# Gate and up by Strassen's algorithm over 1024 tokens, activations through DRAM, down with k outermost: one change to a four-layer kernel on one Trainium2 core

## The chip, the cores and the metric

The kernel runs on one core of a Trainium2 chip. Its time is device microseconds, the median of three runs. TensorE (PE) does the matrix products; VectorE (DVE), ScalarE (ACT) and GpSimd (POOL) do the rest; SyncE (SP) issues most transfers, POOL and ACT some. A product reads its operands from SBUF and adds up in PSUM, eight banks of 128 x 512 words.

## The reference

`x` is (32, 64, 1024): 32 batches, 64 tokens each, 1024 channels at the gate and up layer. Cut to what matters:

```python
x = x + einsum('bct,bcd->bdt', x, W0[cond])                    # a 64x64 block per batch
gate = x @ W_gate.T + 0.5 * lora(x, A_gate, B_gate)            # F = 2752, rank 16, LoRA chosen per batch
up   = x @ W_up.T   + 0.5 * lora(x, A_up, B_up)
act  = silu(gate) * up
x = x + act @ W_down.T + 0.5 * lora(act, A_down, B_down)
x = x + masked_long_convolution(x)                             # S4D kernel rows K, y = K * x + D x, length mask
x = x + einsum('bct,bcd->bdt', x, W3[subj]) + bias
```

All is float32. A large product a @ b is done as hi(a) @ hi(b) + hi(a) @ lo(b) + lo(a) @ hi(b), where hi is the value rounded to the short format of the fast matmul and lo the remainder: three matmuls for each block of 128 x 128 weights.

## The kernel before

The 2048 tokens are four chunks of 512 (eight batches each), taken one after another. For each chunk:

- The first layer: x and 64 x 64 weight pairs (`wbd`), four pairs a chunk, into PSUM (L755). ScalarE copies out the high part `xhi` (L621), VectorE forms the low part `xlo` (L1217). Both stay in SBUF for the chunk.
- Weights come in units. SP loads a unit into `raw` (two buffers), ScalarE makes `whi` (`hi`, L637, L610, L674), VectorE makes `wlo` (`lo`, L1129, L1236, L1273), TensorE uses both (`products`, L727 to L731). A unit's buffer is loaded again when its low part is done; its halves are written again when TensorE has done with them.
- Two units give the LoRA's A products. Then `width_block` (L784) runs over 21 blocks of 128 columns of F: a gate half into PSUM bank 0 and an up half into bank 1, each 8 x 3 matmuls of 128 x 128 by 512 tokens and four of 256 tokens for LoRA B (`lora_b`, L775). ScalarE applies Silu to the gate (L643), VectorE multiplies with up (L1181) and splits the activation into `act_hi` and `act_lo`, which stay in SBUF for the whole chunk. A last half block of 64 gate and 64 up columns (the rests) follows.
- Down: eight output blocks `lb`, each over all 22 blocks of F (k innermost), two units each (`down_a`, `down_b`), two PSUM banks in turn. `residual` (L1191) adds `xhi` and `xlo` and ACT stores the result to `x1_dram`; chunk 3 stays in SBUF.
- POOL gathers each batch's LoRA weights from the tables into DRAM tensors in the order of batches (`bgu_of`, `agu_of`, `ad_of`, `bd_of`), from which SP then loads whole units.

The S4D kernel rows are made on VectorE and ScalarE between the blocks of chunk 0, with one step on TensorE (`s4d_kernel`, L741). After chunk 3 comes the tail: 64 convolutions and the last layer. Every engine works through its own list in program order; semaphores count what others have done. SP, POOL and ACT issue their transfers in the order of their own lists.

```python
for k in range(first, first + nblk):
    for n, (wt, r) in enumerate(((whi, r_hi), (whi, r_lo), (wlo, r_hi))):
        ins = pe.matmul(bank, wt[:, w, k, :], r(k), start=start and k == first and n == 0,
                        stop=stop and k == first + nblk - 1 and n == 2)
```

## Time and profile before

| | |
|---|---|
| median of 3 runs | 1829.92 us (1829.58 to 1830.3) |
| span of the profiled execution | 1830.0 us |
| its own time | the span; it lies within the three runs |
| PE busy | 1795.7 us, 98% |
| DVE busy | 841.9 us, 46% |
| ACT busy | 534.5 us, 29% |
| POOL busy | 182.8 us, 10% |
| moved by DMA | 261.98 MB, mean 143 GB/s |

The profile is of one execution. Busy time counts instructions of an engine; its idle time is put down to the event that ended it. Matmuls overlap one another, so their mean duration (388 ns for 512 columns) is longer than their spacing. PEld is the loading of weights, which overlaps matmuls. PEclk is the clock that TensorE was granted, as a share of full speed.

### The profile page before, as it was taken

What the parts mean: (1) busy time and instruction counts of PE and PEld (TensorE: products, weight loads), DVE (VectorE), ACT (ScalarE), POOL (GpSimd) and SP (SyncE); (2) the same over time, 40 slices, a digit from 0 to 9 for tenths busy, and PEclk for the clock granted to TensorE, in tenths of its full rate; (3) what the DMA queues carried; (4) which work ended last, traced back from release to release, by engine and by line L of the source; (5) the groups of instructions that cost most, each with busy time, mean ns of one, the idle gap of its engine ahead of it and who ended that gap; (6) DMA issues with size and microseconds to landing.
All of it is one profiled execution on the core that took longest, in us unless ns stands there. A gap on an engine that the chain in (4) does not pass through costs nothing.

```text
span 1830.0 us, 27921 instructions
## 1 busy us (share of the span) xinstructions
PE 1795.7 (98%) x9336; PEld 1540.6 (84%) x9336; DVE 841.9 (46%) x1074; ACT 534.5 (29%) x646; POOL 182.8 (10%) x311
## 2 busy tenths in 40 slices
PE   5999999999999999999999999999999999999998
PEld 5888888888888888888888888888888888879997
DVE  3867433334344334334433344335434344328887
ACT  2342222112222222112222222113222222126665
POOL 4400442000000000000000000003400000003230
PEclk8999999999999999999999999999999999999999
DMA  6533777432333335333333335333333336346764
GB/s 211 161 101 120 259 257 236 149 120 93 113 103 113 115 106 172 124 115 104 106 115 114 103 113 175 120 109 112 119 113 104 115 110 210 104 157 237 240 195 184
DMA packets 124096, 261.98 MB, mean 143 GB/s; under 512 B 27046, under 2 KB 62342, under 8 KB 123686
## 3 DMA queue, kind: packets, MB, share of 16 engines
q1 hardware_dynamic: 108726, 231.46, 38.9%
q0 software_dynamic: 10992, 23.31, 3.9%
q10 hardware_dynamic: 4352, 6.88, 1.0%
q8 instruction: 13, 0.21, 0.0%
q14 instruction: 13, 0.11, 0.0%
HBM read 246.61 MB, written 38.57 MB: 156 GB/s over the span
## 4 chain that ended last, share of the span: by engine, by line
PE 95%; DVE 2%; issue 1%; DMA 1%; POOLq 0%; ACT 0%; POOL 0%; SPq 0%; DVEq 0%
PE ps L731 77%; PE ps L779 5%; PE ps L883 5%; PE ps L880 3%; PE ps L912 1%; PE ps L755 1%; PE ps L813 1%; PE ps L816 1%; PE ps L841 1%; PE ps L897 1%; DMA bgu_of_batches<-in_bgu 0%; DVE wlo L1131 0%; DVE u_hl L1309 0%; DMA raw<-bgu_of_batches 0%; PE ps L741 0%
## 5 line engine op out<-in xcount | busy, mean ns | idle before, releaser
L731 PE MATMUL ps<-xhi,whi 128*128 128x512 f32 (+1 forms) x1440 | 559.4, 388 | 10.0 <-DVE wlo L1131 9.3
L731 PE MATMUL ps<-xlo,whi 128*128 128x512 f32 (+1 forms) x1440 | 557.7, 387 | 0.0
L731 PE MATMUL ps<-xhi,wlo 128*128 128x512 f32 (+1 forms) x1440 | 555.7, 386 | 0.0
L1236 DVE TENSOR_TENSOR wlo<-raw,whi 128x1280 fp32r<-128x1280 f32 x160 | 239.9, 1500 | 292.4 <-ACT whi L637 292.2
L731 PEld LDWEIGHTS ps<-xhi,whi 128*128 128x128 f32 x1440 | 272.8, 189 | 61.2 <-issue 7.7
L731 PEld LDWEIGHTS ps<-xhi,wlo 128*128 128x128 f32 x1440 | 272.2, 189 | 55.4
L637 ACT ACTIVATE whi<-raw 128x1280 fp32r<-128x1280 f32 x168 | 214.1, 1274 | 350.1 <-PE ps L779 327.6
L731 PEld LDWEIGHTS ps<-xlo,whi 128*128 128x128 f32 x1440 | 272.9, 190 | 47.3
L731 PE MATMUL ps<-act_hi,whi 128*128 128x512 f32 x672 | 262.5, 391 | 0.0
L731 PE MATMUL ps<-act_lo,whi 128*128 128x512 f32 x672 | 262.2, 390 | 0.0
L731 PE MATMUL ps<-act_hi,wlo 128*128 128x512 f32 x672 | 261.8, 390 | 0.0
L1181 DVE TENSOR_TENSOR act<-silu,ps 128x512 f32<-128x512 f32 x88 | 60.5, 688 | 225.4 <-PE ps L779 225.3
L643 ACT ACTIVATE silu<-ps 128x512 f32<-128x512 f32 x84 | 50.5, 601 | 388.7 <-PE ps L779 388.7
L674 ACT ACTIVATE whi<-raw 128x1536 fp32r<-128x1536 f32 x48 | 71.5, 1490 | 273.6 <-PE ps L731 133.9
L731 PEld LDWEIGHTS ps<-act_hi,wlo 128*128 128x128 f32 x672 | 126.2, 188 | 26.4
L731 PEld LDWEIGHTS ps<-act_hi,whi 128*128 128x128 f32 x672 | 126.3, 188 | 25.3
L731 PEld LDWEIGHTS ps<-act_lo,whi 128*128 128x128 f32 x672 | 126.3, 188 | 24.9
L1273 DVE TENSOR_TENSOR wlo<-raw,whi 128x1536 fp32r<-128x1536 f32 x48 | 84.3, 1757 | 128.7 <-ACT whi L674 128.4
L446 POOL DMA_DIRECT2D wbd<-in_w x60 | 31.7, 528 | 1005.5 <-issue 1005.5
L779 PE MATMUL ps<-t_hl,wlo 128*128 128x256 f32 x416 | 108.5, 283 | 0.0
L779 PE MATMUL ps<-t_hl,whi 128*128 128x256 f32 x416 | 107.1, 281 | 0.0
L883 PE MATMUL ps<-ug,toep 128*128 128x192 f32 (+5 forms) x768 | 102.3, 284 | 0.0
(188 smaller groups left out, 1623.1 us busy)
## 6 DMA issues: line engine op xcount, KB each, us to landing
raw<-in_wgu SPq DMA_DIRECT2D x172, 512.0 KB, 3.3
rtoep<-k_dram SPq DMA_DIRECT2D x64, 512.0 KB, 4.4
raw<-in_wd SPq DMA_DIRECT2D x96, 256.0 KB, 2.9
raw<-bgu_of_batches SPq DMA_DIRECT2D x336, 64.0 KB, 2.9
raw<-in_wd SPq DMA_DIRECT2D x32, 640.0 KB, 3.8
bgu_of_batches<-in_bgu POOLq DMA_DIRECT2D x30, 352.0 KB, 4.2
xn<-in_x SPq DMA_DIRECT2D x16, 512.0 KB, 6.1
out<-ostage SPq DMA_DIRECT2D x16, 512.0 KB, 2.6
```

Of the source, the lines that this page charges most:

```text
L446: pool.dma_start(wv[64 * g:64 * g + 64, bass.ds(n, 1), g, :], table[bass.ds(k, 1)].rearrange("o c d -> c o d")).then_inc(landed, 16)
L637: act.activation(whi[:, g, 0:KB + 2, :], raw[:, g, 0:KB + 2, :], ACT.Copy).then_inc(hi_done[g], 1)
L643: act.activation(silu[:, :], ps[:, GATE, :], ACT.Silu).then_inc(silu_done, 1)
L674: act.activation(whi[:, i, :, :], raw[:, i, :, :], ACT.Copy).then_inc(hi_done[i], 1)
L731: ins = pe.matmul(bank, wt[:, w, k, :], r(k), start=start and k == first and n == 0, stop=stop and k == first + nblk - 1 and n == 2)
L755: ins = pe.matmul(ps[:, b + k // 4, (k % 4) * P:(k % 4) * P + P], xn[:, q, k * P:(k + 1) * P], wbd[:, bass.ds(c * CP + q, 1), :].rearrange ...
L779: ins = pe.matmul(bank[:, half * HT:half * HT + HT], wt[:, w, k + half, :], t_hl[:, g, half, :], start=False, stop=stop and half == 1 and ...
L880: pe.matmul(y[:, d * B:], tile[:, j, block], u_hl[:, j, part, 0:n], start=d == 0 and m == 0, stop=False)
L883: ins = pe.matmul(y[:, d * B:], toep[:, j, block], u[:, 0:n], start=False, stop=d == KB - 1)
L1181: tt(act32[rows, :], silu[rows, :], up, ALU.mult).then_inc(mul_done, 1)
L1236: tt(wlo[:, g, 0:KB + 2, :], raw[:, g, 0:KB + 2, :], f32(whi[:, g, 0:KB + 2, :]), ALU.subtract).then_inc(lo_done[g], 1)
L1273: tt(wlo[:, i, :, :], raw[:, i, :, :], f32(whi[:, i, :, :]), ALU.subtract).then_inc(lo_done[i], 1)
```

## The change

Two chunks are taken together as a superchunk of 1024 tokens. The four quarters of a block product (gate and up columns by lower and upper half of the channels, times halves of the channels by chunk) are combined by Strassen's algorithm in Winograd's form: seven products of 12 matmuls for eight. Four sums of weight quarters per block (`sums_of_a`) and four of x per superchunk (T1 to T4) are formed on VectorE. Seven x operands with high and low parts fill the SBUF, so x before the layer goes to DRAM (`x0_dram`) and comes back for the residual; the activations go to DRAM (`act_dram`) block by block and come back for down, 22 loads a chunk through three buffers. Down takes k outermost, three k blocks a unit and four output blocks in four PSUM banks, in two passes (M0 to M7, M8 to M15). Chunk pairs' LoRA weights are gathered before each superchunk. The S4D steps stand in the down stages of chunks 0 and 1. The weights of w0 are gathered again for the second superchunk.

The core of the diff, PE first (`silu_done`, `gu_v`, `w_lo`, `t_lo` are what it waits for):

```diff
-                def width_block(f):
-                    pe.wait_ge(silu_done, c * FB + f + 1)
-                    pe.wait_ge(lo_done[0], nth(c, 2) + f + 1)
-                    products(ps[:, GATE, :], 0, KB, x_hi, x_lo, True, False)
...
+            def product(bank, o, x, start):
+                for k in range(KH):
+                    for m, (wt, r) in enumerate(((whq, xth), (whq, xtl), (wlq, xth))):
+                        ins = pe.matmul(ps[:, bank, :], wt[o][:, k, :], r[x][:, k, :],
+                                        start=start and k == 0 and m == 0,
+                                        stop=start and k == KH - 1 and m == 2, skip_group_check=not start)
+                ins.then_inc(prod, 1)
...
+            def gate_up(s, fg):
+                pe.wait_ge(w_lo, fg * 7 + 1)
+                pe.wait_ge(silu_done, fg * 2 + 1)
+                product(0, 0, B11, True)
...
+                pe.wait_ge(gu_v, fg * 8 + 4)
+                pe.wait_ge(t_lo, 4 * s + 1)
+                product(1, 1, T2, True)
...
+                product(2, 2, T3, True)
...
+                product(3, 3, T1, True)
+                pe.wait_ge(w_lo, fg * 7 + 5)
+                pe.wait_ge(gu_v, fg * 8 + 9)
+                product(0, 4, B21, False)
+                pe.wait_ge(l_lo, fg + 1)
+                lora_b(0, 0, 0, False)
+                lora_b(1, 1, 1, True)
...
+                product(2, 5, T4, False)
+                lora_b(2, 1, 0, False)
...
+                product(3, 6, B22, False)
+                lora_b(3, 0, 1, False)
```

VectorE and ScalarE in the block loop (`fg` is the block being multiplied, `fg + 1` the next one's weights), and the last block of a superchunk:

```diff
+            def gate_up(s, half, fg, par):
+                nx = 1 - par
+                dve.wait_ge(q_in[nx], q_count(s, nx, half + par))
+                sums_of_a(fg + 1, nx)
+                lo_operand(fg + 1, nx, 0)
+                sum_u2(fg)
+                lo_operand(fg + 1, nx, 1)
+                sum_u3(fg)
+                lo_operand(fg + 1, nx, 2)
+                sum_c22a(fg)
+                lo_operand(fg + 1, nx, 3)
+                lo_operand(fg + 1, nx, 4)
+                sum_c22(fg)
+                lo_operand(fg + 1, nx, 5)
+                sum_c21(fg)
+                act_21(fg)
+                lo_operand(fg + 1, nx, 6)
+                sum_c12(s, fg)
+                act_22(fg)
+                lo_lora(fg + 1)
+            def gate_up_last(s):
...
+                sum_u2(fg)
+                lo_acts(0)
+                sum_u3(fg)
+                lo_acts(4)
+                sum_c22a(fg)
+                lo_acts(8)
+                sum_c22(fg)
+                lo(du(c, 0), DO[0])
+                sum_c21(fg)
+                act_21(fg)
+                lo_acts(12)
+                sum_c12(s, fg)
+                act_22(fg)
+                lo_acts(16)
+                dve.wait_ge(lora_done, fg * 4 + 4)
+                lo(du(c, 1), DO[1])
+                for k in (20, 21):
+                    lo_act(c, k)
...
+                copy_p1(s, fg)
+                act.wait_ge(q_in[nx], q_count(s, nx, half + par))
+                for o in range(7):
+                    if o in (1, 2, 3, 6):
+                        act.wait_ge(s_step, fg * 4 + {1: 7, 2: 5, 3: 6, 6: 8}[o])
+                    act.wait_ge(prod, fg * 7 + o + 1)
+                    hi_operand(fg + 1, nx, o)
+                    if o == 4:
+                        silu_11(fg)
+                silu_12(fg)
+                act.wait_ge(lora_done, fg * 4 + 4)
+                hi_lora(fg + 1)
```

The start of a superchunk on VectorE (its second half) and SP, the last block on SP, and the first unit of down on PE:

```diff
+                tt(t1[:, :, :], x32[B12][:, :, :], x32[B11][:, :, :], ALU.subtract).then_inc(t_sum, 1)
+                lo(n + 4, "RM")
+                lora_t(s, 2)
+                dve.wait_ge(x0_out, 64 * (s + 1))
...
+                tt(x32[B11][:, :, :], x32[B22][:, :, :], t1[:, :, :], ALU.subtract).then_inc(t_sum, 1)
+                tt(x32[B12][:, :, :], x32[B22][:, :, :], x32[B12][:, :, :], ALU.subtract).then_inc(t_sum, 1)
+                lora_t(s, 3)
...
+                tt(x32[B21][:, :, :], x32[B21][:, :, :], x32[B11][:, :, :], ALU.subtract).then_inc(t_sum, 1)
+                lo(n + 5, "RL")
+                dve.wait_ge(t_sum, 4 * s + 4)
+                lo_t(s, 1, T2, x32[B11][:, :, :])
+                dve.wait_ge(q_in[0], q_count(s, 0, 0))
+                sums_of_a(F0(s), 0)
+                lo_operand(F0(s), 0, 0)
...
+                lo_t(s, 2, T3, x32[B12][:, :, :])
+                lo_operand(F0(s), 0, 2)
+                lo_t(s, 3, T1, t1[:, :, :])
...
+                if s == 0:
+                    gather_a(0)
+                    for q in (4, 5):
+                        load_x(q)
+                    sp.wait_ge(agu_in[0], HB * 16)
+                    load_lora_a(0, 0)
+                    gather_a(3)
+                    sp.wait_ge(agu_in[1], HB * 16)
+                    load_lora_a(0, 1)
+                    gather_b_0()
...
+                for part in range(2):
+                    c = 2 * s + part
+                    sp.wait_ge(l0_hi, 2 * (s * SCP + 4 * part + 4))
+                    for half in range(2):
+                        sp.dma_start(x0_dram[c, half * KH:half * KH + KH].rearrange("k p t -> p k t"),
+                                     x32[QUAD[part][half]][:, :, :]).then_inc(x0_out, 16)
+                    if part == 0:
...
+                        load_lora_a(s, 3)
+                load_rest(s)
...
+            def gate_up_last(s):
+                c, fg = 2 * s, LAST_F[s]
+                for k in range(9):
+                    load_act(c, k)
+                sp.wait_ge(prod, fg * 7 + 3)
+                load_down_unit(c, 0)
+                for k in range(9, 15):
+                    load_act(c, k)
+                store_act(c, FULL - 1, fg)
+                load_act(c, 15)
+                sp.wait_ge(prod, fg * 7 + 6)
+                load_down_unit(c, 1)
+                for k in range(16, 19):
+                    load_act(c, k)
+                store_act(c + 1, FULL - 1, fg)
+                for k in range(19, FB):
+                    load_act(c, k)
...
+                        if m == 0 and kk == 0 and g == 0:
+                            if c % 2 == 1:
+                                pe.wait_ge(res_done, (c - 1) * KB + 4)
+                            elif h == 0:
+                                pe.wait_ge(silu_done, LAST_F[c // 2] * 2 + 3)
+                            else:
+                                pe.wait_ge(gu_v, LAST_F[c // 2] * 8 + (12, 13, 15)[h - 1])
```

`evict` on ScalarE copies each pair's first product out twice for each of two quarters, once in float32 and once as the high part. `load_act` waits until VectorE has taken the activation three before it. In `start(0)` POOL gathers eight more blocks of w0 and then 14 blocks of `bgu` of 352 KB; the rest LoRA unit (RL) waits for all 16.

## Rows read from the trace of the kernel before

**Rows 1.** The page's busy us, share of the span, instructions, by engine

```profile
PE 1795.7 (98%) x9336; PEld 1540.6 (84%) x9336; DVE 841.9 (46%) x1074; ACT 534.5 (29%) x646; POOL 182.8 (10%) x311
```

**Rows 2.** The page's chain that ended last, shares of the span by engine

```profile
PE 95%; DVE 2%; issue 1%; DMA 1%; POOLq 0%; ACT 0%; POOL 0%; SPq 0%; DVEq 0%
```

**Rows 3.** Stretches: us, busy PE, PEld, DVE, ACT, POOL, clock, DMA share, GB/s

```profile
0.00:434.60 434.60, 413.61 (x2087) 350.18 (x2088) 210.38 (x249) 114.16 (x113) 98.01 (x181) 0.99 0.54 175
...
434.60:837.00 402.40, 401.34 (x1961) 339.38 (x1960) 159.12 (x173) 100.19 (x98) 0.00 (x0) 1.00 0.37 118
...
1641.60:1830.00 188.40, 178.05 (x1377) 172.49 (x1376) 152.98 (x305) 121.72 (x241) 46.83 (x65) 0.99 0.62 215
```

**Rows 4.** The chain in order of time: start us, us, what

```profile
38.53 8.32 PE ps L731 x24
...
46.85 0.47 PE ps L779 x4
...
434.72 7.16 PE ps L755 x64
...
454.59 5.47 PE ps L731 x24
...
730.45 14.31 PE ps L731 x63
```

**Rows 5.** Timeline, startup and kernel rows' product: start us, us, engine, line

```profile
4.95 4.59 SPq L291 DMA_DIRECT2D agu_of_batches<-in_agu  x4
...
14.75 1.84 SPq L298 DMA_DIRECT2D bgu_of_batches<-in_bgu  x2
...
15.02 0.67 POOL L455 DMA_DIRECT2D bgu_of_batches<-in_bgu  x1 [0.86 <-issue]
...
16.60 0.67 POOL L455 DMA_DIRECT2D bgu_of_batches<-in_bgu  x1 [0.90 <-issue]
...
16.99 1.62 SPq L273 DMA_DIRECT2D raw<-agu_of_batches  x3
...
28.22 0.63 ACT L610 ACTIVATE whi<-raw 128x512 fp32r<-128x512 f32 x1 [2.82 <-DMA raw<-agu_of_batches]
...
172.71 4.24 PE L741 MATMUL ps<-vv,uu 128*32 128x32 f32 x128
```

**Rows 6.** Timeline of ScalarE and VectorE: single operations on 512 or 2048

```profile
21.73 0.62 ACT L610 ACTIVATE whi<-raw 128x512 fp32r<-128x512 f32 x1
...
22.25 0.62 ACT L611 ACTIVATE whi<-raw 128x512 fp32r<-128x512 f32 x1
...
23.00 0.68 DVE L1129 TENSOR_TENSOR wlo<-raw,whi 128x512 fp32r<-128x512 f32 x1
...
23.60 0.68 DVE L1131 TENSOR_TENSOR wlo<-raw,whi 128x512 fp32r<-128x512 f32 x1
...
56.58 2.29 DVE L1012 TENSOR_TENSOR uu<-s_w,jj 128x2048 f32<-128x2048 f32 x1
```

**Rows 7.** Groups by line and form: busy us, mean ns of one, idle before

```profile
L643 ACT ACTIVATE silu<-ps 128x512 f32<-128x512 f32 x84 | 50.5, 601 | 388.7 <-PE ps L779 388.7
```

**Rows 8.** DMA issues: count, KB each, median us from issue to landing

```profile
raw<-in_wd SPq DMA_DIRECT2D x96, 256.0 KB, 2.9
...
x_dram<-x1out ACTq DMA_DIRECT2D x24, 256.0 KB, 2.0
...
x1s<-x_dram SPq DMA_DIRECT2D x2, 2048.0 KB, 9.4
```

**Rows 9.** GB/s in 40 slices of the stretch from 300 to 330 us

```profile
GB/s 35 172 396 320 261 273 184 20 0 0 0 0 0 75 184 335 339 182 139 218 281 393 421 432 415 399 410 366 229 239 235 399 243 20 11 0 71 289 366 224
```

**Rows 10.** Stretches as in rows 3, without matmuls and just after

```profile
27.00:30.30 3.30, 0.54 (x5) 0.34 (x4) 1.29 (x2) 1.15 (x2) 1.57 (x9) 1.00 0.33 82
...
30.30:33.80 3.50, 3.48 (x17) 3.50 (x18) 0.00 (x0) 0.00 (x0) 1.50 (x3) 0.52 0.65 203
```

**Rows 11.** Timeline of the tail's beginning: the first convolution product

```profile
1644.32 0.51 PE L880 MATMUL ps<-u_hl,toep_h 128*128 128x256 f32 x2 [2.71 <-DVE u_hl L1309]
```

More of the change, by code:

```diff
@@ L37 @@
 NST = 64
+NSC = 2
 NCH = 4
@@ new lines, in evict, with hi_t @@
+            def evict(s, q):
+                act.wait_ge(l0_done, s * SCP + q + 1)
+                b, part, cols = L0_BANK[q % 3], q // CP, slice(q % CP * P, q % CP * P + P)
+                for half in range(2):
+                    o = QUAD[part][half]
+                    y = ps[:, b + half, :].rearrange("p (k m) -> p k m", m=P)
+                    copy(x32[o][:, :, cols], y)
+                    copy(xth[o][:, :, cols], y).then_inc(l0_hi, 1)
+            def hi_t(o, src):
+                copy(xth[o][:, :, :], src).then_inc(t_hi, 1)
@@ new lines, in silu_11, with silu_12, hi_act @@
+            def silu_11(fg):
+                act.wait_ge(lora_done, fg * 4 + 1)
+                act.wait_ge(gu_v, fg * 8 + 9)
+                act.activation(g11[:, :], ps[:, 0, :], ACT.Silu).then_inc(silu_done, 1)
+            def silu_12(fg):
+                act.wait_ge(gu_v, fg * 8 + 15)
+                act.activation(c12[:, :], c12[:, :], ACT.Silu).then_inc(silu_done, 1)
+            def hi_act(c, k):
+                g = c * FB + k
+                act.wait_ge(ast_in[g % 3], 16 * (g // 3 + 1))
+                rows = slice(0, REST) if k == FULL else slice(0, P)
+                copy(act_hi[k][rows, :], ast[rows, g % 3, :]).then_inc(act_hi_done, 1)
@@ new lines, in product, with lora_b @@
+            def product(bank, o, x, start):
[5 more added lines that the diff above has]
+                ins.then_inc(prod, 1)
+            def lora_b(bank, g, ch, start):
+                for half in range(2):
+                    grp = 2 * ch + half
+                    for m, wt in enumerate((lhi, llo)):
+                        ins = pe.matmul(ps[:, bank, half * HT:half * HT + HT], wt[:, g, grp, :],
+                                        t_hl[:, g, grp, :], start=start and half == 0 and m == 0,
+                                        stop=start and half == 1 and m == 1, skip_group_check=not start)
+                ins.then_inc(lora_done, 1)
@@ L866, in _ @@
+            for s in range(NSC):
+                start(s)
+                with pe.Fori(0, FULL) as f:
+                    gate_up(s, f + F0(s))
+                for c in (2 * s, 2 * s + 1):
+                    down(c)
             with pe.Fori(0, C // TRING) as g:
@@ L1292, in _ @@
+            for r in range(NCH * KB - 4, NCH * KB):
+                residual(r)
+            dve.wait_ge(par_in, 11 * 16)
             dve.tensor_copy(len_f[:, :], len_i[:, :]).then_inc(mask_ready, 1)
```

1486 lines of the change are left out of this document (889 added, 597 removed).

## Prediction

> **What bounds the kernel now.** I read the page's busy times first: TensorE is busy for 1795.7 us, 98% of the span, VectorE for 46% [rows 1]. The chain that ended last says the same of the path: 95% of it is TensorE's own work, 2% VectorE, 1% DMA [rows 2]. The stretches by chunk say where the rest is: chunk 1 takes 402.4 us and TensorE is busy in 401.3 of them; chunk 0 takes 434.6; the tail (convolution and the last product) takes 188.4 [rows 3]. So in the four chunks only fewer or cheaper matmuls can pay, and any new wait of TensorE is added in full. The spacings come from the chain in order of time: 24 products of 512 columns take 5.47 us and 63 take 14.31, so a matmul costs 0.2267 us and each fresh group 0.03 more; the four LoRA matmuls of a block's half cost 0.47, so the half is 5.94; 64 instructions of the first product (one chunk's) cost 7.16 [rows 4]. The profiled execution's span, 1830.0, is the median of the runs (1829.92) to within 0.1, so sums against it need no correction. Chunk 0 is 32.2 us longer than chunk 1; 4.2 of that is the kernel rows' product [rows 5], 28.0 is filling.
>
> **What the change removes.** Before, a column block of gate and up over two chunks is 4 halves of 24 matmuls, 96. After it is 7 products of 12, 84. Over 21 blocks and two superchunks 504 matmuls go: 504 x 0.2267 = 114.3 us. Seven fresh groups stand for four: 42 x 3 x 0.03 = 3.8 back. Net -110.5. LoRA, rest, first product and down keep their matmuls; one block is 7 x 2.75 + 4 x 0.47 = 21.1 us.
>
> **Whether VectorE keeps up in the block loop.** It now forms four weight sums, seven low parts, eight sums of products, and a LoRA low part of 1024. An operation on 512 elements is 0.68, and the next follows after 0.60 when independent [rows 6]; I take the same from PSUM: 19 x 0.65 + 1.25 = 13.6 of 21.1 us. What decides is order. From the end of product 7 VectorE must do low part 7 (0.75 to 1.45, behind ScalarE's copy), c12, wait for Silu (0.60 [rows 7]), act_22 (to 3.6), the LoRA low part behind ScalarE's copy (to 5.1), four sums (to 7.7), one low part, then u2: 9.0. TensorE needs u2 before product 5 of the next block, 0.47 + 4 x 2.75 = 11.5 later. Slack 2.4 us; I cost the loop at nothing, covered by those four products. If the cover is gone each microsecond costs 42.
>
> **The two starts.** Work of TensorE before the first Strassen product: 14.3 (first product of eight pairs) + 4 x 2.9 (LoRA A) + 12.8 (rest and its LoRA) = 38.7. Second superchunk, from the end of down: TensorE's own order and ScalarE's eight pairs at four copies each (0.52 back to back [rows 6], 2.1 a pair) end the last copy-out at 22.8: 20.2 for the matmuls ahead of it (14.3 + 2 x 2.9), the rest for the copies of the last pair. Then 2 MB of x0 is stored and 0.5 MB of rest weights follows in SP's queue: 2 MB took 9.4 us from issue to landing [rows 8], but a filled queue moved over 400 GB/s [rows 9]; I take 9.2 for both, 7 to 12. From that landing VectorE is the path: 1.1 (ScalarE's copy of 1024) + 1.4 low part of it; 2.1 LoRA, twice (five operations on 256 elements, estimated at 0.42); three differences of 2048 at 2.29 [rows 6], 6.8; 1.2 and 2.2 for two low parts of 1024 and 2048; four sums 2.6; low part 0.7: together 20.3, within rounding. First product at 22.8 + 9.2 + 20.3 = 52.3, idle 13.6. Product 5 then waits for u2, which stands behind six low parts, the low parts of T3, T1, T4 (2.2 each), the rest activations with a round trip to DRAM, the LoRA part and the next block's sums: 17.0 us after product 1's start against 11.0. Another 6.0. Before, two chunk starts lost 1.1 each [rows 3]. So +17.4.
>
> First superchunk: 14 gathers of 352 KB on POOL, 1.57 apart [rows 5], run from about 22 to 46, because eight gathers of w0 stand ahead. SP issues four gathers of A in 4.6 us [rows 5] twice before it loads the second LoRA unit, at 18.6; that lands at about 23.5, and ScalarE's copy-outs, which stand behind it, end the fourth pair at 32.6; the store and the LoRA unit behind it share the engines with the gathers and land near 50; the last copy-out ends at 53. With 9.2 + 20.3: first product at 82.5, idle 43.8, and the same 6.0. Before: 28.0 + 2 x 1.1 = 30.2. So +19.6; between +10 (gathers take less of the engines) and +32.
>
> A queue's order matters twice here. Before, three loads issued at 16.99 behind two gathers reached ScalarE at 28.22 [rows 5]: 11 us for 0.5 MB. The Trainium skill (DMA: Bandwidth & Descriptors, Queues, rings and completion order) has it that each DMA engine takes descriptors in ring order; by this rule the rest weights land after the 2 MB store, and without it each start would be about 4.5 us shorter, 9 in all. The 11 us agree with it.
>
> **Into down.** Activations now return from DRAM: 22 loads of 256 KB through three buffers, each released by VectorE. 256 KB takes 2.0 us stored and 2.9 loaded in threes [rows 8]; I take 2.5, plus 0.6 copy, 0.7 low part, 0.2 of hand-over: 4.0 a round, three in flight, so 1.33 an activation at best. In the last block the first load can be issued at 3.7 (behind act_22's store). Following the order written out: VectorE frees product 7 in time; activation 11 is ready at 21.9, the down unit's low part at 24.5, Silu at 25.7, act_21 at 26.5, activation 15, whose load SP issues only after act_21, at 30.9, and c12, which the fourth bank of M0 waits for, at 31.5. TensorE finished at 21.0 and can place only three groups of three meanwhile: 8.5 lost. M1's low part stands behind activation 19, whose load stands behind act_22's store: 43.3 against M0's end at 37.7, 5.6 lost. Together 14 a superchunk, +28; at 2.0 a load some 20, at 2.9 some 36. The skill's same page (Anatomy of one DMA) gives 2.0 us fixed and 436 GB/s: 2.6 for 256 KB, an estimate, and by it +30.
>
> **Clock.** After 27.0 to 30.3, where TensorE was busy for 0.5 us, the granted clock was 0.52 for 3.5 us, the lower of its levels, 1.2 of 2.4 GHz, and 17 matmuls of 256 columns stood 0.206 apart [rows 10], not 0.12 as in the LoRA's four: 1.5 lost. The first 24 matmuls from 38.53 took 8.32 us for 5.47: 2.9 lost [rows 4]. Five exposed gaps of 3 us or more in all (product 5 at one start, M0 and M1 twice) at 2: +10; 0 to 17.
>
> **Down itself.** 36 matmuls, 8.2 us, cover a unit's copy and its low part (1536 elements, under 2.1 each as three of 512) and 768 KB. The kernel rows' operations on VectorE move from the block loop into down, up to three of 2048 elements a unit, under 6.9: 1 us. Six loads of x (3 MB) ahead of a down unit: 3 us. +4 (0 to 10). The w0 gathers for the second half are 32 on POOL, 50 us at 1.57, over the 58 from M8 to the end: nothing, though not by much.
>
> **Tail.** Before, the first convolution came 2.7 us after the last product [rows 11]. Now residual 31, the mask and the first halves follow: +0.6.
>
> **Sum.** 1829.9 - 110.5 + 17.4 + 19.6 + 28 + 10 + 4 + 0.6 = 1799.0.
>
> **Rivals.**
> (a) VectorE takes over the block loop. For: slack of 2.4 in a chain of ten steps; against: each step is priced from rows. The gain is gone when a block is 30.9 / 42 = 0.74 us late, so when the chain takes 12.2 instead of 9.0, a third of a microsecond a step. With 1.2 late a block: 1799 + 50 = 1849, slower.
> (b) The DRAM trips are dearer: 9.4 for a 2 MB store alone, gathers holding the startup, 2.9 a load. 2 x 3 + 12 + 8 = 26: 1825.
> (c) Gaps are mostly covered: loads at 2.0, startup +10, no clock loss, chain steps overlapped: 1799 - 8 - 10 - 10 - 2 = 1769. For: stores of 256 KB land in 2.0.
> (d) The products don't get cheaper, because 12 at a time don't keep TensorE's pace. Against: the first matmuls of a group cost only 0.03 together [rows 4]. At 0.3 a product: 294 x 0.3 = 88, 1887, slower.
>
> **Chances and range.** My own sum within 12 us (1787 to 1813) 0.48; (b) 0.20; (c) 0.18; (a) 0.11; (d) 0.03. The range for 8 in 10 takes in (c) and (b): 1768 to 1830; all of it is faster but the last 4 us. A change under 0.2% (3.7 us) can't be told from none; faster needs under 1826.3: the sum, (c) and most of (b), 0.82. Same 0.05. Slower 0.13, from (a), (d) and the end of (b).
>
> **What would show it.** Right: in the block loop products every 2.75 us, a block in 21.1, no wait of TensorE for u2 or a low part after the first block; first product near 82; start of the second superchunk to its first product near 52; TensorE waiting for Silu, c12 and a low part at the head of each down, 14 together; a lower granted clock only behind these. Wrong: a wait for gu_v or w_lo in every block (a); gathers landing beyond 60 (b); no wait at M1 (c). What would break the forecast most is the order on VectorE, which I followed.

## The result and the profile after

The changed kernel takes 1823.84 us (median of five runs, 1818.38 to 1826.2) against 1830.3 for the kernel before beside it (1829.58 to 1834.66): a ratio of 0.9957, interval 0.994 to 0.9974. It is faster by 6.5 us, about 0.4%; 31 were forecast. The profiled execution of the changed kernel is the fastest of the five, 1818.38 us, so 5.5 us have to be kept in mind when sums are made against it; its span, against which stages are counted, is 1816.9.

The page's busy row, and the chain that ended last by engine; they answer to [rows 1] and [rows 2]:

```profile
PE 1712.1 (94%) x8832; PEld 1466.9 (81%) x8832; DVE 1067.0 (59%) x1562; ACT 646.4 (36%) x988; POOL 179.6 (10%) x306
...
PE 83%; DMA 5%; DVE 5%; ACT 3%; issue 2%; SPq 1%; DVEq 0%; ACTq 0%; POOL 0%; POOLq 0%
```

504 matmuls are gone (9336 to 8832) and TensorE is busy for 83.6 us less; the other 27 of the 110.5 are matmuls that take longer, most of it at the lower clock (busy time times the clock that it lacked, added up over stretches of 4 us, is 35 us after and 5 before), and the time in which it does nothing (span less busy) rose by 70.5, from 34.3 to 104.8. The path is no longer TensorE's: 5% each of DMA and VectorE have entered it.

Stretches of the changed kernel, columns as in [rows 3]: the first superchunk to the end of its down, the second superchunk, and the tail; then the start of the second superchunk up to product 5 of its first block.

```profile
0.00:830.10 830.10, 769.13 (x3794) 649.48 (x3795) 481.02 (x664) 269.05 (x381) 93.17 (x175) 0.97 0.51 158
830.10:1624.70 794.60, 761.95 (x3664) 642.11 (x3663) 431.85 (x591) 255.69 (x366) 39.48 (x66) 0.98 0.43 130
1624.70:1816.90 192.20, 180.97 (x1377) 175.36 (x1376) 154.15 (x307) 121.70 (x241) 46.95 (x65) 0.97 0.61 208
...
830.10:906.68 76.58, 57.50 (x336) 51.43 (x335) 56.86 (x77) 38.45 (x60) 0.00 (x0) 0.89 0.52 165
```

Before, the same two superchunks took 837.0 and 804.6 us. The block loop, in the chain in order of time (start, us, what):

```profile
105.94 4.34 PE ps L1126 x12
110.28 0.94 PE ps L1136 x8
...
117.66 13.63 PE ps L1126 x60
131.29 0.95 PE ps L1136 x8
132.24 2.75 PE ps L1126 x12
134.99 0.47 PE ps L1136 x4
135.46 2.75 PE ps L1126 x12
138.21 0.47 PE ps L1136 x4
```

A group of 12 is 2.75 us, as forecast. The 60 are products 1 to 5; the next block begins at 138.68, 21.02 later, and so 19 times in each superchunk without a wait. (The 4.34 of the first row is product 5 of block 0, behind a wait and at the low clock.) So the gain was made in full in the loop, and the rest was lost around it. Stage by stage, the prediction's terms laid on the stages against the profiled execution (us; M0 and M1 are the first two units of down):

| stage | forecast | measured |
|---|---|---|
| 0 to product 5 of block 0 | 99.5 | 105.9 |
| from there to block 1 | 12.1 | 11.7 |
| 19 blocks | 401 | 399.4 |
| start of the last block to M1 | 45.3 | 48.6 |
| M1 to the end of down, both chunks | 265.4 | 264.4 |
| end of down to product 5 of the next block 0 | 69.3 | 76.6 |
| from there to block 1 | 12.1 | 12.0 |
| 19 blocks | 401 | 399.4 |
| last block to M1 | 45.3 | 47.1 |
| M1 to the end of down | 257.2 | 259.5 |
| tail | 189 | 192.2 |

The first start. Timeline of ScalarE (start, us, idle before it and what ended that), then GB/s in 40 slices of the stretch from 28 to 55 us, after and (second fence) before:

```profile
53.53 1.15 ACT L822 ACTIVATE whi<-raw 128x512 fp32r<-128x512 f32 x2 [5.81 <-DMA raw<-agu_of_batches]
...
68.19 1.06 ACT L822 ACTIVATE whi<-raw 128x1024 fp32r<-128x1024 f32 x1 [11.57 <-DMA raw<-in_wr]
...
GB/s 198 238 324 367 409 401 419 387 373 384 370 344 376 411 355 387 411 410 391 410 391 394 388 413 401 385 402 404 378 407 373 364 338 288 356 200 107 38 78 285
```

```profile
GB/s 61 30 18 0 115 364 385 150 137 372 346 164 30 24 0 24 0 121 352 341 199 30 0 24 0 121 279 404 213 26 14 17 8 0 24 11 14 176 419 270
```

Before, DMA came in short bursts, a mean of 132 GB/s; now it is full for 25 us, a mean of 344, where the first part of the x0 store (2 MB, issued at 33.6), the gathers of the LoRA weights and SP's loads meet. The load of the fourth LoRA unit was issued behind that store and reached ScalarE at 53.5; the rest weights needed 11.6 us after ScalarE was ready for them.

The second start, timeline of VectorE: the last two residual sums of the chunk before, then the low parts of x0.

```profile
835.59 0.69 DVE L1670 TENSOR_TENSOR x1out<-ps,xr 128x512 f32<-128x512 f32 x1 [1.73 <-DMA x_dram<-x1out]
839.17 0.69 DVE L1670 TENSOR_TENSOR x1out<-ps,xr 128x512 f32<-128x512 f32 x1 [2.88 <-DMA x_dram<-x1out]
839.77 4.89 DVE L1538 TENSOR_TENSOR b_lo<-x_b,b_hi 128x512 fp32r<-128x512 f32 x8
```

VectorE waits 1.7 and 2.9 us for the store that frees its staging buffer, and eight low parts stand behind it; the last copy-out ended 30.1 us after the end of down, where I had 22.8. TensorE stands still for 4.5 us until the first of these low parts are done (0.2 in run 6, without the waits), and the first of the two LoRA A groups behind them, 24 matmuls at a granted clock of 0.63, takes 4.6 us for the 2.9 of the next:

```profile
837.82 4.54 issue
842.36 4.60 PE ps L1073 x24
...
850.53 2.87 PE ps L1073 x24
```

Neither the wait nor this loss was in my sum. The weights then landed 9.5 later (forecast 9.2) and VectorE's chain to the first product took 19.7 (20.3).

The head of down, timeline of TensorE and, last, of the tail's first convolution:

```profile
546.38 0.76 PE L1210 MATMUL ps<-act_hi,whi 128*128 128x512 f32 x1 [7.71 <-ACT g L892]
552.29 0.79 PE L1210 MATMUL ps<-act_hi,whi 128*128 128x512 f32 x1 [1.73 <-DVE c L1639]
565.68 0.80 PE L1210 MATMUL ps<-act_hi,whi 128*128 128x512 f32 x1 [5.27 <-DVE wlo L1529]
...
1628.36 0.80 PE L1296 MATMUL ps<-u_hl,toep_h 128*128 128x256 f32 x2 [3.58 <-DVE u_hl L1827]
```

M0 waits for silu_11 (line 892), then for c12, M1 for its low part: the three waits that were forecast, 14.7 us together for 14.1 (12.2 in the second superchunk). In the tail 3.6 us pass before the first product, for 2.7 in [rows 11].

### The profile page after: what moved, and what is told of

The parts are those of the page before. It is cut to its first block, busy times and chain, and to the rows that moved or that the text cites. A ratio compares the mean times of both kernels' runs of the same rounds, so it can differ in the third digit from the quotient of the medians.

```text
span 1816.9 us, 27570 instructions
## 1 busy us (share of the span) xinstructions
PE 1712.1 (94%) x8832; PEld 1466.9 (81%) x8832; DVE 1067.0 (59%) x1562; ACT 646.4 (36%) x988; POOL 179.6 (10%) x306
## 4 chain that ended last, share of the span: by engine, by line
PE 83%; DMA 5%; DVE 5%; ACT 3%; issue 2%; SPq 1%; DVEq 0%; ACTq 0%; POOL 0%; POOLq 0%
PE ps L1126 41%; PE ps L1210 25%; PE ps L1299 5%; PE ps L1136 4%; DMA ast<-act_dram 3%; PE ps L1296 3%; DVE wlo L1529 1%; PE ps L1327 1%; ACT whi L822 1%; DMA raw<-agu_of_batches 1%; DMA raw<-in_wr 1%; PE ps L1227 1%; PE ps L1224 1%; PE ps L1056 1%; PE ps L1312 1%
## 5 line engine op out<-in xcount | busy, mean ns | idle before, releaser
L822 ACT ACTIVATE whq<-rq 128x512 fp32r<-128x512 f32 x294 | 184.4, 630 | 518.2 <-PE ps L1126 417.7
L1598 DVE TENSOR_TENSOR wlq<-rq,whq 128x512 fp32r<-128x512 f32 x294 | 201.6, 687 | 225.3 <-ACT whq L822 225.3
L1529 DVE TENSOR_TENSOR wlo<-raw,whi 128x1536 fp32r<-128x1536 f32 (+2 forms) x84 | 127.8, 1529 | 267.3 <-ACT whi L822 267.1
L822 ACT ACTIVATE whi<-raw 128x1536 fp32r<-128x1536 f32 (+3 forms) x96 | 115.8, 1215 | 401.5 <-PE ps L1210 314.8
L1126 PE MATMUL ps<-b_hi,whq 128*128 128x512 f32 x504 | 200.2, 397 | 14.6 <-DVE u L1608 9.6
L1126 PE MATMUL ps<-b_lo,whq 128*128 128x512 f32 x504 | 199.7, 396 | 0.0
L1126 PE MATMUL ps<-b_hi,wlq 128*128 128x512 f32 x504 | 198.5, 394 | 0.0
L1126 PE MATMUL ps<-t_hi,whq 128*128 128x512 f32 x504 | 196.6, 390 | 0.0
L1126 PE MATMUL ps<-t_lo,whq 128*128 128x512 f32 x504 | 196.6, 390 | 0.0
L1126 PE MATMUL ps<-t_hi,wlq 128*128 128x512 f32 x504 | 196.1, 389 | 0.0
L1210 PEld LDWEIGHTS ps<-act_hi,wlo 128*128 128x128 f32 x672 | 128.8, 192 | 27.5
L1126 PEld LDWEIGHTS ps<-t_hi,whq 128*128 128x128 f32 x504 | 94.9, 188 | 18.6
```

Of the source, the lines that this page charges most:

```text
L822: return act.activation(dst, src, ACT.Copy)
L1126: ins = pe.matmul(ps[:, bank, :], wt[o][:, k, :], r[x][:, k, :], start=start and k == 0 and m == 0, stop=start and k == KH - 1 and m == 2, ...
L1210: ins = pe.matmul(ps[:, g * 4 + h, :], wt[i][:, kk * 4 + h, :], a[k][:, :], start=k == 0 and n_ == 0, stop=False)
L1529: ins = tt(w_low, r, f32(w_high), ALU.subtract)
L1598: tt(wlq[o][:, :, :], rq[par][:, o, :, :], f32(whq[o][:, :, :]), ALU.subtract).then_inc(w_lo, 1)
```

## The experiments

All start from the changed kernel (1823.84 us); "P5" is product 5 of block 0. Ratios are to the kernel before, which ran beside each at 1830.9 to 1831.2.

**1. Order at the head of down.** ScalarE in the last block (VectorE in the same spirit; SP loads activations 13 to 15 only behind the second down unit):

```diff
-                for o, k0, k1 in ((0, 0, 4), (1, 4, 8), (2, 8, 12), (3, 12, 15)):
+                for o, k0, k1 in ((0, 0, 4), (1, 4, 8), (2, 8, 9)):
...
-                silu_11(fg)
-                hi_act(c, 15)
-                act.wait_ge(prod, fg * 7 + 5)
-                for k in (16, 17, 18):
-                    hi_act(c, k)
+                silu_11(fg)
+                hi(du(c, 0), DO[0])
+                for k in range(9, 12):
+                    hi_act(c, k)
+                silu_12(fg)
```

> Only the order of work in the last block of each superchunk changes: silu_11 before the activations that are read back, the products' sums ahead of activations 9 to 11, the second down unit loaded after activation 12 and prepared before 13. Theory (the head of down is late because ScalarE and VectorE process read-back activations, 4.1 us a round trip for three, ahead of the operations that M0 and M1 wait for; in the changed kernel M0 waits 7.7 + 1.7 us and M1 5.3 us): from the last block's start to M1 falls from 48.6 to about 37 us in the first superchunk and from 47.05 to about 37 in the second, the time falls by about 20 us. Rival (the round trips themselves set the start of M1, in whatever order): M1 stays within 3 us of its place, and the time falls by under 6 us.

1818.58 us (ratio 0.9927, 0.991 to 0.9943), 5.3 less where 20 were expected. Timeline of TensorE:

```profile
544.53 0.50 PE L1208 MATMUL ps<-act_hi,whi 128*128 128x512 f32 x1 [2.12 <-DVE wlo L1527]
557.00 0.50 PE L1208 MATMUL ps<-act_hi,whi 128*128 128x512 f32 x1 [4.02 <-DVE wlo L1527]
574.12 0.80 PE L1208 MATMUL ps<-act_hi,whi 128*128 128x512 f32 x1 [7.06 <-DVE wlo L1527]
```

From P5 to M1 it is 447.7 us for 459.7, 12 less, as expected. But M2, which had waited for nothing, now waits 7.1 us, and from M1 to the end of down it is 273.4 us for 264.3: nine of the twelve given back. The chain in order of time shows why: M2's weights are issued behind activations 19 to 21, which come by three at a time.

```profile
558.95 3.81 DMA ast<-act_dram
562.75 0.02 issue
562.77 0.64 ACT act_hi L821
...
566.40 4.37 DMA raw<-in_wd
```

The order of the operations was one part of the cause; the order of the loads in SP's queue is the other.

**2. The loads reordered too.** SP's part; ScalarE and VectorE take the units in the order in which they are loaded, and the third unit's load in down is left out:

```diff
-                for k in range(9):
+                for k in range(6):
                     load_act(c, k)
-                sp.wait_ge(prod, fg * 7 + 3)
+                sp.wait_ge(prod, fg * 7 + 2)
                 load_down_unit(c, 0)
-                for k in range(9, 15):
+                for k in range(6, 12):
                     load_act(c, k)
-                store_act(c, FULL - 1, fg)
-                load_act(c, 15)
                 sp.wait_ge(prod, fg * 7 + 6)
                 load_down_unit(c, 1)
-                for k in range(16, 19):
+                store_act(c, FULL - 1, fg)
+                for k in range(12, 15):
+                    load_act(c, k)
+                load_down_unit(c, 2)
+                for k in range(15, 19):
                     load_act(c, k)
```

> The last block of each superchunk again, now with the loads reordered too: the first down unit is loaded after activation 5 (once product 2 is done), the second after 11, the third after 14 and not after 21; the operations that use them stand in the order in which they land, silu_11 and the sums ahead of activations 9 to 11. The first try moved the waits of M0 (7.7 us) but met the landing of the second unit (M1 waited 4.0 us) and of the third (M2 waited 7.1 us, where it had waited for nothing before). Theory (the head of down is a matter of order in the one DMA queue and on ScalarE and VectorE): M0 starts at the end of the last block's products, 39.5 us after the preceding block's hand-over at M0's old 546.4 less 7 to 8, M1 and M2 follow without waits over 2 us, and each superchunk is 12 to 16 us shorter, the time 24 to 32 us below the changed kernel's. Rival (the 22 activations read back through three buffers, 4.1 us for each three, and the 786 KB units fill the time, so that any order only moves the wait): 6 us less, as with the first try.

1795.24 us (0.981, 0.9794 to 0.9827): 28.6 less, in the middle of what was expected. TensorE's waits at M0 and M1 are 1.43 and 1.48 us in the first superchunk (1.41 and 2.25 in the second):

```profile
547.51 0.50 PE L1216 MATMUL ps<-act_hi,whi 128*128 128x512 f32 x1 [1.43 <-DVE c L1645]
555.40 0.50 PE L1216 MATMUL ps<-act_hi,whi 128*128 128x512 f32 x1 [1.48 <-DVE wlo L1535]
```

In the 5 us from M1's start the granted clock (before the last two columns) is 1.00, where it was 0.61 (run 8 shows that row):

```profile
555.40:560.40 5.00, 5.00 (x22) 4.13 (x23) 3.91 (x5) 3.60 (x5) 0.00 (x0) 1.00 0.60 180
```

P5 to M1 takes 445.8 us and M1 to the end of down 264.3: nothing is given back. Without any wait or low clock M1 would start 29.3 us after the last block (an estimate: 21.0 for the block and 36 matmuls of 0.2267), so the changed kernel loses 19.3 and 17.8 us at its two heads; 13.9 and 11.5 come back here between P5 and M1. So most of that loss was order, not the trip of the activations through DRAM. The first matmul after each wait takes 0.50 us here, where it took 0.76 to 0.80 in the changed kernel.

**3. SP's queue in the starts.**

```diff
                 load_lora_a(s, 2)
+                if s == 0:
+                    sp.wait_ge(agu_in[3], HB * 16)
+                load_lora_a(s, 3)
                 for part in range(2):
...
                     if part == 0:
-                        if s == 0:
-                            sp.wait_ge(agu_in[3], HB * 16)
-                        load_lora_a(s, 3)
-                load_rest(s)
+                        load_rest(s)
```

> Only the order in which the DMAs of a superchunk's start are issued changes: the fourth group of LoRA A weights before the 2 MB copy of x0's first part, the weights of the rest block before the copy of its second part. Theory (these loads are late because they stand behind 2 MB stores in one queue: 53.53 in the first start, where the group's last copy-out waited 5.8 us, and 11.57 and 9.51 us of waiting for the rest block's weights): the fifth product of block 0 comes 13 us sooner in the first start (105.94 to about 93) and 4 to 6 us sooner in the second (76.6 to about 71.5 us after the end of down), the time falls by about 18 us. Rival (the order is of no account, since the sums of the x parts wait for the stores' landing anyway): the two starts stay within 3 us of their lengths, the time within 5.

1804.95 us (1803.89 to 1808.3; 0.9851, 0.9834 to 0.9867), 18.9 less. The profiled execution is the slowest of the four, 1808.3 us, 10.1 below that of the changed kernel, and the two starts account for these 10. In the second start P5 comes 70.9 us after the start's first matmul for 76.8 (counted so here and below; from the end of down it is 0.2 less), as expected. In the first it comes at 101.9, which is 4.1 before the profiled execution of the changed kernel and up to 10 before those of other runs (run 7), not 13. The last copy-out is 5.7 earlier, but then VectorE's sums, which overwrite x0, wait for the store. The chain in order of time:

```profile
50.99 0.38 SPq L523
51.37 0.04 issue
51.41 17.17 DMA x_dram<-x_b
68.58 0.02 issue
68.61 2.29 DVE x_b L1700
```

The 2 MB need 17.2 us there, while the DMA engines are full; 9.4 was the time of a load of that size [rows 8]. But VectorE waits only 2.2 us for the store. More is lost before: the fourth LoRA unit, now ahead of every store, still takes 14.8 us (16.2 behind the store), and ScalarE waits as long as before for the rest weights, though they are issued at 45.4, ahead of the second store. The chain, then ScalarE, then the stretch of the store:

```profile
28.12 14.75 DMA raw<-agu_of_batches
...
62.25 1.06 ACT L822 ACTIVATE whi<-raw 128x1024 fp32r<-128x1024 f32 x1 [11.29 <-DMA raw<-in_wr]
...
50.99:68.60 17.61, 8.59 (x35) 7.66 (x36) 7.89 (x12) 1.06 (x1) 7.35 (x14) 0.71 1.04 355
```

In the first start the order is worth a few us. The rest is lost while the DMA engines are full, and that they are its cause is argued from these rows: no run empties them.

**4. The gathers held back.** `pool.wait_ge(prod, 5)` ahead of `gather_down` on GpSimd.

> Only GpSimd's gathers of the down LoRA weights, which begin at 52.7 us in the changed kernel, are held back until the fifth product of the first block. Theory (in the first start the DMA is full from 28 to 55 us and again from 58 us on, so these gathers lengthen the loads of the rest block's weights, for which ScalarE waits 11.6 us): that wait is 2 to 4 us shorter, the first start by as much, and the time falls by 2 to 4 us; nothing later moves, since the gathers are due at 537 us only. Rival (the loads wait for the 2 MB stores ahead of them in their own queue alone): no change within the 1818 to 1826 us of the changed kernel's runs.

1818.92 us (1817.85 to 1821.43; 0.9935, 0.9919 to 0.9952). ScalarE waits 10.8 us for the rest weights and P5 comes at 106.4, between the two traces of the changed kernel (105.9 and, in run 7, 108.1). The time is 4.9 below the changed kernel's first median, but only 3.7 below that of run 7, which is about what can be told. Inconclusive; if there is a gain, it is not shown where it comes from. These gathers begin at 52.7 us, the full stretch at 28: the traffic in it is the LoRA B weights of this superchunk, the store and SP's loads, which this start needs.

**5. U2 first.** `sum_u2(fg)` moved ahead of `sums_of_a` in VectorE's block.

> Only VectorE's order in a block changes: the sum U2 of the block comes before the four sums of the next block's A parts. Theory (at block 0 product 5 waits for U2, which stands behind four sums and a low part, 3.4 us after product 4's end; in the loop U2 has 2.7 us of slack, so its place there is free): the fifth product of block 0 comes 3.4 us sooner in each start, the blocks stay at 21.02 us, the time falls by about 7 us. Rival (in the loop the A sums become the late ones): a block grows above 21.02 us, 0.5 us each would cost 20 us in all.

1815.11 us (1811.13 to 1822.13; 0.992, 0.989 to 0.995), 8.7 less for 7 expected. The runs spread by 11 us and the interval overlaps that of the changed kernel, so the gain rests on the trace: in the second start P5 comes at 73.4 us for 76.8, 3.4 less, and in the first it follows product 1 after 15.7 us for 18.0. The blocks stay at 21.02.

**6. Residual sums between the low parts.**

```diff
-                    for r in range(2 * KB - 4, 2 * KB):
-                        residual(r)
-                for q in range(4):
-                    lo_x(s, q)
+                    residual(2 * KB - 4)
+                    residual(2 * KB - 3)
+                    lo_x(s, 0)
+                    lo_x(s, 1)
+                    residual(2 * KB - 2)
+                    lo_x(s, 2)
+                    residual(2 * KB - 1)
+                    lo_x(s, 3)
```

> Only VectorE's order at the start of the second superchunk changes: low parts of x0 between the last four residual sums, not behind them. Theory (the two residual sums wait 1.73 and 2.88 us for the store of their staging buffer, and the low parts, which the LoRA A products wait for, stand behind them: the 7.3 us by which this start is longer than forecast are this): the fifth product of block 0 comes 3 to 5 us sooner after the end of the first superchunk (76.6 to about 72.5), nothing else moves, the time falls by about 4 us. Rival (copy-outs wait for something else): 76.6 stays within 1 us.

1821.85 us (0.9942, 0.9925 to 0.9958), not to be told from the changed kernel. The two waits for the store are gone and the last copy-out ends 27.5 us after the start's first matmul for 30.3, but P5 only moves from 76.8 to 75.9, since the rest weights keep ScalarE waiting 1.9 us longer:

```profile
874.36 1.06 ACT L822 ACTIVATE whi<-raw 128x1024 fp32r<-128x1024 f32 x1 [11.44 <-DMA raw<-in_wr]
```

My account that the whole excess of this start was this wait falls. With the waits gone the copy-outs wait for the third and the fourth LoRA unit (ScalarE idle for 2.6 and 1.8 us), the fourth behind the first 2 MB of the store, and then the landing of 2 MB and 0.5 MB behind it takes its part.

**7. The changed kernel again.**

> The changed kernel again, unaltered, as the measure for the others of this call: 1823.8 us with a spread of 1818 to 1826, and the first start (product 5 of block 0) anywhere from 105.9 to 111.9 us, as it was in the profiled runs whose first start was left as it is.

1822.66 us (1820.98 to 1823.14), P5 at 108.1. In the profiled runs whose first start was left alone (1, 2, 6, 7 and 8) P5 came at 108.1 to 111.9, in the first one at 105.9. So the stage table flatters that stage by some 2 to 6 us. But the first start is not all of the spread: this execution's span is 4.5 us longer than that of the first, 2.2 of it in the first start and 2.9 on the way from P5 to M1 in the two superchunks, and its tail is 2.9 shorter, 189.3 us. The tail's code is the same in all runs, and in those that keep every matmul it takes 184.0 to 189.7 us from its first convolution product to the end. The clock granted in its first 9.3 us is 1.00 in run 2 (184.0), 0.82 here (185.7) and 0.66 in the first profile (188.5); but run 1 has 188.6 at 0.82, so that is not all of it. The rows of the first profile and of this run:

```profile
1624.70:1634.00 9.30, 5.71 (x26) 5.64 (x26) 5.83 (x11) 6.84 (x15) 3.60 (x5) 0.66 0.49 155
```

```profile
1632.10:1641.40 9.30, 5.88 (x35) 5.68 (x34) 6.46 (x14) 7.07 (x15) 3.60 (x5) 0.82 0.54 159
```

**8. Fillers before M1.** `for _ in range(16): pe.matmul(ps[:, 7, :], act_hi[0][:, 0:P], act_hi[0][:, :], start=True, stop=True)` ahead of M1's waits.

> The changed kernel with 16 matmuls of 512 columns, whose result nothing uses, on TensorE ahead of its wait for M1 (5.3 and 3.7 us). They fit inside the wait, and the granted clock, which was 0.54 in the 5 us after the wait, should then stay at 1.0: M1's first matmuls take 0.227 us each for 0.42, 1.5 to 2 us less after each of the two waits, 3 to 4 us less in all. If the low clock there has another cause, no change, or up to 7 us more if the fillers delay M1.

1820.45 us (1817.06 to 1822.87), 2.2 below run 7, too little to tell by the times. The 5 us from M1's start, first of the changed kernel and then of this one, each in the first and the second superchunk:

```profile
565.68:570.68 5.00, 5.00 (x14) 4.00 (x15) 2.99 (x3) 1.48 (x1) 0.00 (x0) 0.61 0.52 146
1365.15:1370.15 5.00, 5.00 (x16) 4.00 (x17) 2.99 (x3) 1.49 (x1) 2.73 (x6) 0.68 0.54 152
```

```profile
568.80:573.80 5.00, 5.00 (x22) 4.14 (x23) 2.98 (x3) 1.58 (x2) 0.00 (x0) 1.00 0.49 138
1369.03:1374.03 5.00, 5.00 (x15) 3.96 (x16) 2.98 (x3) 1.49 (x1) 2.52 (x5) 0.66 0.49 130
```

In the first superchunk M1 starts 459.4 us after P5 (459.7 without), so the fillers fit in the wait; the clock is 1.00 after them for 0.61, and from M1 to the end of down it is 262.4 us for 264.3 and 265.0 (run 7). So about 2 us after this wait are the clock's. In the second superchunk the same fillers gave nothing: after them M1 still waits 1.8 us (1.4 in the first), the clock is 0.66, and from M1 to the tail's first product it is 263.3 us for 263.2. So half of what was expected came, and fillers do not keep the clock up each time.

**9. VectorE's slack, from above.** Two idle operations of 2048 elements ahead of U2 in 40 blocks.

> VectorE gets two extra operations of 2048 elements (2.29 us each, whose results nothing uses) ahead of the sum U2 in each of 40 blocks. It prices the rival that VectorE overtakes the block loop: its chain from the last product's end to U2 ends 2.7 us before product 5 asks for it, so 4.6 to 4.8 us more should make each block longer by 1.9 to 2.1 us, 23.0 us for 21.02, and the time longer by 76 to 84 us. If the slack were none, 184 to 192 us; if VectorE's work were hidden in some other way, 0.

1940.94 us: 117 more, against 80. TensorE's waits for U2, and two windows of 25 us in the loop:

```profile
PE ps L1127 <- DVE u L1609: 98.8, 40, 9.4
...
225.00:250.00 25.00, 22.94 (x102) 18.85 (x101) 17.93 (x23) 6.89 (x11) 0.00 (x0) 0.93 0.32 88
250.00:275.00 25.00, 22.83 (x109) 18.84 (x108) 19.39 (x24) 7.52 (x12) 0.00 (x0) 1.00 0.38 106
```

The waits are 98.8 us, of which about 10 are those of the two block 0s: 2.2 a block, as a slack of 2.4 to 2.7 gives. Over them comes the clock: U2 mostly follows U2 after 23.4 to 23.5 us, but in about every third block after 25.0, and there the granted clock dips. A block is 24.0 on the mean for 21.02 (120 us of span over 40), of which some 0.6 to 0.8 is the clock.

**10. A cut behind U2.** `range(KH - 1 if o in (5, 6) else 0, KH)` in `product`: 9 of 12 matmuls of products 6 and 7 left out.

> Leaves out 9 of the 12 matmuls of product 6 and of product 7 in every block (part of the computation is left out), 18 x 0.2267 = 4.08 us of TensorE's time. If TensorE alone set the loop, a block would take 16.9 us. By the slack of 2.7 us read from the trace VectorE's chain (product 7's end to U2) becomes the bound: a block takes about 21.02 - 2.7 = 18.3 us, 2.7 x 42 = 113 us less in all, and product 5 waits for U2 1.4 us in each block. The other outcome is 171 us less.

1668.77 us, 155 less. Neither of the two forecasts: the blocks are at 16.89 us, 4.13 less, with no wait for U2 in the loop. I had placed the slack wrongly: VectorE's chain runs from product 7 to U2 beside products 1 to 4, which a cut in 6 and 7 leaves alone. What it shows is that TensorE alone sets the loop up to this cut. The 38 blocks account for 157 us; TensorE's waits at the heads of down are longer than in the changed kernel.

**11. A cut ahead of U2.** The same for products 3 and 4.

> Leaves out 9 of the 12 matmuls of product 3 and of product 4 in every block (part of the computation is left out). With products 6 and 7 cut the block went to 16.9 us and U2 was still in time: VectorE's chain runs from the end of product 7 to U2, beside products 1 to 4, so that only a cut among these eats its slack. Theory (slack 2.7 us): products 1 to 4 take 11.0 - 4.1 = 6.9 us, the chain 8.3, product 5 waits 1.4 us a block, and as in the run with the two extra operations the clock falls in some blocks, at 0.5 to 1 us more: 18.3 to 19.3 us a block, 70 to 110 us less in all. If U2 is in time again: 16.9 us a block, 165 us less.

1737.27 us, 86.6 less, inside the 70 to 110.

```profile
PE ps L1127 <- DVE u L1609: 76.2, 40, 10.5
```

A block takes 18.74 us. The same 18 matmuls bring 155 us behind U2 and 87 ahead of it.

**12. Runs 2, 3, 5 and 6 together.**

> The four reorderings together: heads of down with the loads reordered (28.6 us less than the changed kernel's 1823.84 when alone), the queue of the starts (18.9 less), U2 first (8.7 less), residual sums between the low parts (2.0 less). They touch different stretches, so they should add up: 1823.84 - 58 = 1766 us, between 1760 and 1773. If they share one cover (the same DMA queue), under 45 us in all, 1779 or more.

1765.8 us (1765.22 to 1770.61; 0.9652, 0.9635 to 0.967), 58 less than the changed kernel and 3.5% faster than the kernel before. The effects add up (58.2 when the four are added). P5 comes at 94.9 us and, in the second start, 63.8 after its first matmul (76.8): 12.9 less, where the three edits had given 5.9, 3.4 and 0.9 alone. That is 2.7 more than their sum. A reading that fits is that the residual sums, worth 1 us behind the old queue, find their gain once the loads stand ahead of the stores; no run has these two edits alone. Its busy row:

```profile
PE 1695.3 (96%) x8832; PEld 1452.9 (82%) x8832; DVE 1071.0 (61%) x1562; ACT 641.5 (36%) x988; POOL 179.3 (10%) x306
```

## Why the prediction was right and wrong

- **Removed matmuls, -110.5: right.** Blocks of 21.02 us for 21.1, 19 in a row in each superchunk without a wait.
- **VectorE in the loop: right.** Slack 2.4 forecast, 2.7 read in the trace, and 2.2 a block of wait when 4.6 was added (run 9). Rivals (a) and (d) are false. The price of 1.2 us late a block would have been higher than my 50, for the clock adds to it.
- **Second start, +17.4: too small by 7.3, the largest error in one place of the profiled execution.** The step "TensorE's own order and ScalarE's copies end the last copy-out at 22.8" failed: 30.1. I looked at TensorE and ScalarE and not at what stands ahead of the low parts on VectorE, two residual sums that wait for a store: TensorE stood still for 4.5 us, and then lost 1.7 to the low clock in the first LoRA A group, which I had priced at full clock. Run 6 shows that without these waits 2.8 of the 7.3 come off the last copy-out and 0.9 off the start; the next in line, the LoRA units and then the rest weights in SP's queue, take the rest. The term of the landing, 9.2, and the chain of 20.3 were right (9.5 and 19.7), though the 9.4 on which it leaned is a load of 2 MB and not a store. With the loads ahead of the store this start is 5.9 us shorter (run 3), where the prediction had about 4.5. The Trainium skill (DMA: Bandwidth & Descriptors, Queues, rings and completion order) has it that each DMA engine takes descriptors in ring order; this start of run 3 agrees.
- **First start, +19.6: too small by 6.4, and by 9 to 12 in the runs with P5 at 108.1 to 111.9.** The step that failed is "gathers, the store and the LoRA unit land near 50, last copy-out at 53": the unit landed at 53.5, the copy-out ended at 56.7, and the rest weights came 11.6 later and not 9.2; P5 then followed product 1 after 18.0 us for 17.0. Ahead of run 3 I put this on their place in SP's queue; it shows that with the unit and the weights ahead of the stores they still take 14.8 us and 11.3 us, so the order alone does not explain them. The DMA engines are full there, and run 4, which took some gathers out, moved nothing that can be told; which transfers cause how much stays open. My range for it, +10 to +32, held it.
- **Into down, +28, and the clock, +10: the mechanism was right, the size nearly.** The three waits came where they were forecast, 14.7 us for 14.1 in the first superchunk and 12.2 in the second; a round of three loads took 4.1 us for 4.0, but 7.0 where they stand behind a down unit in SP's queue, and c12, followed to 31.5 us after the last block's start, came at 35.2. With the clock the two heads are 3.3 and 1.8 us longer than the sum. The 2.0 us and 436 GB/s of the Trainium skill (DMA: Bandwidth & Descriptors, Anatomy of one DMA), by which the prediction had +30, are a fit of transfers that GpSimd issues; the loads here are SP's, and one of 256 KB took 2.6 us by itself in this trace, as that estimate has it. I had taken the 14 as the cost of the DRAM trip; run 2 shows that most of it was the cost of the order.
- **Down and tail:** 1.3 and 3.2 us more than the sum. In the tail residual 31 waits 1.0 us for its load, and the clock is 0.66 in the first 9.3 us for 0.82 before. Run 7, the same kernel, has 0.82 there and a tail of 189.3 us, for 189 forecast, so most of the tail's 3.2 is spread and no step of the prediction.
- **The reference run:** the misses in the table sum to 19.6. The profiled execution is 5.5 us below the median, its span is 1.5 below its time, and the table's forecasts add up to 1797.2, 1.8 less than the sum: 19.6 + 5.5 + 1.5 - 1.8 = 24.8, by which the forecast was short.

So more than half of the error, 13.7 us and more in the slower executions, is in the two starts, priced as a chain of engines with a fixed DMA time in it; what the runs show in its place is a wait for a store on VectorE, the low clock behind it, and in the first start, as far as is known, full DMA engines. The result is nearest in number to rival (b), dearer DRAM trips, 1825, but that is in part luck. Its terms were 3 for the store in each start, 12 for the gathers in the first and 8 for the loads into down; what came was 7 in the second start, 6 to 12 in the first and 5 into down, and at most the first start's has the cause that (b) gave.

## What to carry to other kernels

When a change moves intermediates through DRAM, list every DMA of the stretch by queue and order before pricing it: a load that stands behind a 2 MB store, and a weight unit that stands behind loads waiting for their buffers, were worth 47 us together here (runs 2 and 3). A wait that is removed is only gained if the next one in line is not as late: runs 1 and 6 gained 5 and 2 us for 20 and 4, and with the loads moved too run 2 brought what run 1 had promised, and run 12 more than its edits had alone. And before saying which engine a cut will expose, draw which of its operations run beside which products: the same 18 matmuls were worth 155 or 87 us.

## What was not expected of the hardware

- In a full stretch every transfer takes long. In run 3 a 2 MB store took 17.2 us from issue to landing while the core moved 355 GB/s, where a load of 2 MB had taken 9.4 before, and 0.5 MB of LoRA weights ahead of it took 14.8.
- Waits of 2.2 us in every block brought the granted clock down, but only in about every third block (run 9). That is dearer than the wait itself suggests: 117 us for 4.6 us of work of which 2.4 are covered.
- After fillers that TensorE ran at a clock of 1.00 the clock still fell in one of two places, behind a wait of 1.8 us (run 8).
- One kernel's runs spread by 8 us here (1818.4 to 1826.2). Two parts vary by some 6 us in the traces though their code is the same: the first start, in which DMA is full (P5 between 105.9 and 111.9), and the tail (184.0 to 189.7 from its first product).
